# Linear attention of an eight-stage network: one unrolled pipeline instead of a loop, and batch norm sums taken in parts

**Profiler page.** One profiled execution on the slowest core, in us unless ns is written; L12 is line 12 of the kernel. 1 busy time (PEld: TensorE's weight loads), 2 busy tenths in 40 slices (PEclk: granted clock), 3 DMA queues, 4 the chain that ended last, 5 costly groups with the idle time before them and its releaser, 6 DMA issues. The chain is left out here.

```text
span 9817.6 us, 168484 instructions
## 1 busy us (share of the span) xinstructions
PE 9032.9 (92%) x62410; PEld 5326.6 (54%) x62410; DVE 5117.5 (52%) x13004; ACT 4389.2 (45%) x8749; POOL 1285.6 (13%) x1700
## 2 busy tenths in 40 slices
PE   6999999999999998758788759999999999999998
PEld 4555545555544365434564645666666666666665
DVE  2233222222233365545335977777777777777764
ACT  2222222222223275534443645555555555555554
POOL 1111111111100022401000220111111111111110
PEclk7788999999999999859997879999999999999998
DMA  6677797888856502301000014444444444444442
GB/s 167 166 193 197 193 258 208 231 230 211 229 141 164 143 2 50 64 14 37 16 2 5 3 33 111 112 110 109 108 109 109 109 109 108 108 108 108 109 118 63
DMA packets 783514, 1144.95 MB, mean 117 GB/s; under 512 B 132868, under 2 KB 558456, under 8 KB 758872
## 3 DMA queue, kind: packets, MB, share of 16 engines
q1 hardware_dynamic: 731640, 956.00, 39.2%
q0 software_dynamic: 51072, 178.29, 4.9%
HBM read 783.42 MB, written 199.49 MB: 100 GB/s over the span
## 5 line engine op out<-in xcount | busy, mean ns | idle before, releaser
L2771 PE MATMUL pk_kv<-pk_wt,pk_table 128*128 128x384 f32 x8192 | 2978.7, 485 | 0.0
L3164 DVE SCALAR_TENSOR_TENSOR pk_wt<-pk_sc,pk_ex 128x768 f32<-128x768 f32 x2048 | 1956.3, 956 | 1090.6 <-ACT pk_ex L2937 1076.1
L2937 ACT ACTIVATE pk_ex<-pk_sc,pk_shift 128x768 f32<-128x768 f32 x2048 | 1835.1, 900 | 1097.8 <-PE pk_sc L2759 1097.7
L2771 PEld LDWEIGHTS pk_kv<-pk_wt,pk_table 128*128 128x128 f32 x8192 | 1493.2, 189 | 686.1
L657 ACT ACTIVATE ft_vtmp<-ft_pa,ft_conv_b 128x512 f32<-128x512 f32 x512 | 352.3, 688 | 1928.7 <-PE ft_pa L545 1928.7
L538 PE MATMUL ft_pa<-ft_img,ft_conv_w 96*32 96x504 f32 (+1 forms) x9216 | 1118.3, 621 | 1.5 <-DMA ft_img<-ft_acts_scratch 1.5
L2759 PE MATMUL pk_sc<-pk_stack,pk_sel 96*128 96x384 bf16 x4096 | 1008.1, 327 | 1.4 <-DVE pk_wt L3164 1.3
L769 DVE SCALAR_TENSOR_TENSOR ft_anew<-ft_vtmp 128x512 f32<-128x512 f32 x512 | 354.6, 693 | 864.3 <-ACT ft_vtmp L657 817.7
L2759 PEld LDWEIGHTS pk_sc<-pk_stack,pk_sel 96*128 96x128 bf16 x4096 | 376.2, 99 | 576.5 <-issue 313.2
L538 PEld LDWEIGHTS ft_pa<-ft_img,ft_conv_w 96*32 96x32 f32 x9216 | 269.2, 113 | 618.3 <-issue 546.0
L545 PE MATMUL ft_pa<-ft_inv_w,ft_zt 128*128 128x256 f32 x2048 | 601.7, 419 | 0.0
(11 more groups left out here) (480 smaller groups left out, 12334.5 us busy)
## 6 DMA issues: line engine op xcount, KB each, us to landing
ft_img<-ft_acts_scratch SPq DMA_DIRECT2D x1152, 256.0 KB
pk_table<-in_pk_table_dram SPq DMA_DIRECT2D x128, 2048.0 KB, 9.6
pk_stack<-pk_piece SPq DMA_DIRECT2D x3072, 48.0 KB, 2.2
ft_acts_scratch<-ft_anew POOLq DMA_DIRECT2D x192, 512.0 KB, 7.3
ft_img<-in_x_dram SPq DMA_DIRECT2D x128, 432.0 KB
ft_lines_scratch<-ft_y POOLq DMA_DIRECT2D x200, 256.0 KB, 6.2
ft_y<-ft_lines_scratch SPq DMA_DIRECT2D x400, 128.0 KB, 6.4
f_share<-f_share_scratch SPq DMA_DIRECT2D x32, 768.0 KB, 7.8
```

The lines of the kernel that those rows point to most:

```text
L2771: mm = pe.matmul(KV[u][:, 0:TG], table[:, u, 2 * c + k, :], wt[:, g % 3, k, :], start=(c == 0 and k == 0), stop=(c == STEPS - 1 and k == 1))
L2937: act.activation(ex[:, g % 2], SC[g % 2][:, :, 0:TG], ACT.Exp, bias=shift[:]).then_inc(ex_ready, 1)
L3164: dve.scalar_tensor_tensor(wt[:, g % 3], SC[g % 2][:, :, 0:TG], 0.0, ex[:, g % 2], ALU.is_ge, ALU.mult).then_inc(wt_ready, 1)
```

**Starting point.**

| | before |
|---|---|
| device time, median of 3 (lowest to highest) | 9822.56 us (9800.98 to 9827.01) |
| the profiled execution's time | 9819.42 us |
| its span | 9817.6 us |
| granted TensorE clock, mean of the span | 0.923 |
| last instruction of the stage before (POOL on H) ends | 4125.9 us |
| first DVE instruction of this stage starts | 4128.7 us |
| first PE product of this stage starts | 4136.3 us |
| last addition into H starts | 4353.2 us |
| next stage's first instruction starts | 4356.0 us |

**Computes.**

```python
    def _L1_attn_ref(feature, W_qk, b_qk, W_v, b_v, gamma, beta):
        QK = jnp.einsum('bnd,kde->bkne', feature, W_qk) + b_qk[None, :, None, :]
        value = jnp.einsum('bnd,de->bne', feature, W_v) + b_v
        query = QK[:, 0]
        key = QK[:, 1]
        sm = jax.nn.softmax(key, axis=1)
        lam = jnp.einsum('bnd,bne->bde', sm, value)
        mean = jnp.mean(lam, axis=(0, 2), keepdims=True)
        var = jnp.var(lam, axis=(0, 2), keepdims=True)
        bn = (lam - mean) * jax.lax.rsqrt(var + BN_EPS)
        bn = bn * gamma[None, :, None] + beta[None, :, None]
        return jnp.einsum('bnd,bde->bne', query, bn)
```

**Patch.** Loops become straight code, and each engine's order is staggered across neighbouring groups with two buffers for most tiles. Keys and queries come from one product with 128 output rows. The column sums of the exponentials come from a 65th column of ones in the values. The layer norm is done in six batches of 1 to 4 groups, the batch norm sums in six parts that are placed between groups and then merged. Batch norm's scale and shift are applied in five parts, and the output products use two banks. The queries are read in place, without a copy.

```diff
+    BATCHES = ((0, 1), (1, 2), (2, 4), (4, 8), (8, 12), (12, 16))
+    PARTS = ((0, 4), (4, 8), (8, 12), (12, 14), (14, 15), (15, 16))
+    SCALED = ((0, 1), (1, 4), (4, 8), (8, 12), (12, 16))
+    NORM_AT = {0: (3, 3), 1: (3, 2), 2: (4, 2), 3: (4, 1), 4: (4, 1), 5: (4, 1), 6: (5, 2), 7: (5, 1), 8: (5, 1), 9: (5, 1)}
+    ROOT_AT = {-1: 2, 1: 3, 4: 4, 8: 5}
+    PART_AT = {4: (0, 1), 5: (0, 1), 6: (0, 1), 7: (0, 1), 8: (1, 1), 9: (1, 1), 10: (1, 1), 11: (1, 1),
+               12: (2, 2), 13: (2, 2), 14: (3, 4), 15: (4, 4)}
+    NP, MOST = len(PARTS), 16
...
-        start_at_base(nc, [h_done, o_done])
...
+        misc, KQ, VB, EB, LB, OB = psum[0], psum[1:3], psum[3], psum[4], psum[5], psum[6:8]
+        ident, wkq, wv = sb("ident", [128, 128]), sb("wkq", [E + 1, 2 * E]), sb("wv", [E + 1, E])
...
+        xn, xt = sb("xn", [T, S, E + 1]), sb("xt", [E + 1, 2, TG])
+        ek, etok, vtok = sb("ek", [E, 2, G, T]), sb("etok", [T, 2, G, E]), sb("vtok", [T, 2, G, E + 1])
+        top, den = sb("top", [E, G]), sb("den", [128, G])
+        qall, lam, dev = sb("qall", [128, NG, TG]), sb("lam", [128, S, E]), sb("dev", [128, MOST, E])
...
+            def keys_queries(n):
+                pe.wait_ge(xt_ready, n + 1)
+                if n >= 2:
+                    pe.wait_ge(e_in, n - 1)
+                    pe.wait_ge(q_ready, n - 1)
+                pe.matmul(KQ[n % 2][:, 0:TG], wkq[:], xt[:, n % 2, :], start=True, stop=True).then_inc(kq_done, 1)
...
+            def contexts(n):
                 pe.wait_ge(etok_ready, n + 1)
                 pe.wait_ge(v_ready, n + 1)
-                pe.wait_ge(q_ready, n + 1)
+                if n >= 1:
+                    pe.wait_ge(lam_read, n)
                 for s in range(G):
-                    mm = pe.matmul(LB[0:E, E * s:E * s + E], etok[:, s, :], vtok[:, s, :], start=True, stop=True)
+                    mm = pe.matmul(LB[HI, (E + 1) * s:(E + 1) * s + E + 1], etok[:, n % 2, s, :], vtok[:, n % 2, s, :],
+                                   start=True, stop=True, skip_group_check=True)
                 mm.then_inc(lam_done, 1)
-            with pe.Fori(0, NG) as n:
-                pe.wait_ge(bn_ready, 1)
-                pe.wait_ge(qg_ready, n + 1)
-                pe.wait_ge(h_done, BASE + n)
+
+            def output(n):
+                pe.wait_ge(scaled, next(p for p, (first, end) in enumerate(SCALED) if first <= n < end) + 1)
+                if n >= 2:
+                    pe.wait_ge(h_done, n - 1)
                 for s in range(G):
-                    mm = pe.matmul(OB[0:T, E * s:E * s + E], qg[:, T * s:T * s + T],
-                                   lam[:, bass.ds(G * n + s, 1), :], start=True, stop=True)
+                    mm = pe.matmul(OB[n % 2][0:T, E * s:E * s + E], qall[HI, n, T * s:T * s + T], lam[HI, G * n + s, :],
...
+            pe.wait_ge(consts_in, 16 * len(consts))
+            turn(0)
+            keys_queries(0)
+            values(0)
+            turn(1)
+            for i in range(NG):
+                if live(i + 1):
+                    keys_queries(i + 1)
+                turn_keys(i)
+                if live(i + 2):
+                    turn(i + 2)
+                if live(i + 1):
+                    values(i + 1)
+                contexts(i)
+            pe.wait_ge(q_ready, NG)
+            for n in range(NG):
+                output(n)
...
+            deviation(0)
+            copy_turned(0)
+            deviation(1)
+            copy_queries(0)
+            copy_values(0)
+            copy_turned(1)
+            exponential(0)
+            deviation(ROOT_AT[-1])
+            for i in range(NG):
+                if live(i + 1):
+                    copy_queries(i + 1)
+                copy_keys(i)
+                if live(i + 2):
+                    copy_turned(i + 2)
+                if live(i + 1):
+                    copy_values(i + 1)
+                    exponential(i + 1)
+                if i in ROOT_AT:
+                    deviation(ROOT_AT[i])
             act.wait_ge(bvar_ready, 1)
-            act.activation(bn[:, 3:4], bn[:, 2:3], ACT.Sqrt).then_inc(bstd_ready, 1)
-            with act.Fori(0, NG) as n:
-                act.wait_ge(o_done, BASE + n)
-                act.wait_ge(q_ready, NG)
-                act.activation(qg[:], qall[:, bass.ds(n, 1), :].rearrange("p o t -> p (o t)"), ACT.Copy).then_inc(qg_ready, 1)
+            act.activation(bn[HI, 3:4], bn[HI, 2:3], ACT.Sqrt).then_inc(bstd_ready, 1)
...
+            def normalise(b):
+                first, end = G * BATCHES[b][0], G * BATCHES[b][1]
+                m = end - first
+                x, c, q = H[:, first:end, :], xc[:, 0:m], sq[:, 0:m]
+                chain(dve.tensor_reduce(st[:, 0, 0:m], x, AX.X, ALU.add))
+                chain(dve.tensor_scalar(st[:, 0, 0:m], st[:, 0, 0:m], 1.0 / E, None, ALU.mult))
+                yield
+                chain(dve.tensor_tensor(c, x, over(st[:, 0, 0:m], E), ALU.subtract))
+                yield
+                chain(dve.tensor_tensor(q, c, c, ALU.mult))
+                yield
+                chain(dve.tensor_reduce(st[:, 1, 0:m], q, AX.X, ALU.add))
+                dve.tensor_scalar(st[:, 2, 0:m], st[:, 1, 0:m], 1.0 / E, EPS, ALU.mult, ALU.add).then_inc(var_ready, 1)
+                yield
+                dve.wait_ge(std_ready, b + 1)
+                chain(dve.reciprocal(st[:, 1, 0:m], st[:, 3, 0:m]))
+                dve.tensor_tensor(xn[:, first:end, 0:E], c, over(st[:, 1, 0:m], E), ALU.mult).then_inc(xn_ready, 1)
+                dve.wait_ge(xn_ready, b + 1)
+                yield
...
+            def divide(n):
+                dve.wait_ge(lam_done, n + 1)
+                sums = LB[HI, 0:G * (E + 1)].rearrange("p (s e) -> p s e", s=G)
+                chain(dve.reciprocal(den[HI], sums[:, :, E]))
+                dve.tensor_tensor(lam[HI, G * n:G * n + G, :], sums[:, :, 0:E], over(den[HI], E), ALU.mult
+                                  ).then_inc(lam_read, 1)
+                dve.wait_ge(lam_read, n + 1)
+
+            def part_moments(p):
+                first, end = G * PARTS[p][0], G * PARTS[p][1]
+                x = lam[HI, first:end, :].rearrange("p s e -> p (s e)")
+                c = dev[HI, 0:end - first, :].rearrange("p s e -> p (s e)")
+                chain(dve.tensor_reduce(total[HI, p:p + 1], x, AX.X, ALU.add))
+                chain(dve.tensor_scalar(mean[HI, p:p + 1], total[HI, p:p + 1], 1.0 / (E * (end - first)), None, ALU.mult))
+                yield
+                chain(dve.tensor_scalar(c, x, mean[HI, p:p + 1], None, ALU.subtract))
+                yield
+                chain(dve.tensor_tensor(c, c, c, ALU.mult))
+                yield
+                chain(dve.tensor_reduce(spread[HI, 0, p:p + 1], c, AX.X, ALU.add))
+                yield
+
+            chain(dve.memset(xn[:, :, E:E + 1], 1.0))
+            for b in (0, 1):
+                for _ in normalise(b):
+                    pass
+            for k in range(2):
+                chain(dve.memset(vtok[:, k, :, E:E + 1], 1.0))
+            for p, (first, end) in enumerate(PARTS):
+                chain(dve.memset(size[HI, p:p + 1], float(G * E * (end - first))))
+            below_top(0)
+            for _ in normalise(2):
+                pass
+            running, parts = {}, {}
+            for i in range(NG):
+                if i >= 1:
+                    divide(i - 1)
+                if live(i + 1):
+                    below_top(i + 1)
+                if i in NORM_AT:
+                    b, count = NORM_AT[i]
+                    now = running.setdefault(b, normalise(b))
+                    for _ in range(count):
+                        next(now)
+                if i in PART_AT:
+                    p, count = PART_AT[i]
+                    now = parts.setdefault(p, part_moments(p))
+                    for _ in range(count):
+                        next(now)
+            divide(NG - 1)
+            for _ in part_moments(NP - 1):
+                pass
...
+            chain(dve.tensor_reduce(bn[HI, 0:1], total[HI], AX.X, ALU.add))
+            chain(dve.tensor_scalar(bn[HI, 0:1], bn[HI, 0:1], each, None, ALU.mult))
+            chain(dve.tensor_scalar(mean[HI], mean[HI], bn[HI, 0:1], None, ALU.subtract))
+            chain(dve.tensor_tensor(mean[HI], mean[HI], mean[HI], ALU.mult))
+            chain(dve.tensor_tensor(spread[HI, 1], mean[HI], size[HI], ALU.mult))
+            chain(dve.tensor_reduce(bn[HI, 1:2], spread[HI].rearrange("p k n -> p (k n)"), AX.X, ALU.add))
+            dve.tensor_scalar(bn[HI, 2:3], bn[HI, 1:2], each, EPS, ALU.mult, ALU.add).then_inc(bvar_ready, 1)
...
+            chain(dve.tensor_tensor(bn[HI, 6:7], bn[HI, 5:6], bn[HI, 0:1], ALU.mult))
+            chain(dve.tensor_tensor(bn[HI, 7:8], beta[HI], bn[HI, 6:7], ALU.subtract))
+            for first, end in SCALED:
+                part = lam[HI, G * first:G * end, :].rearrange("p s e -> p (s e)")
```

(142 more changed lines are left out.)

**Outcome.** Change in run time: -0.91%.

| | before | after |
|---|---|---|
| median of 5 runs | 9822.56 us | 9724.29 us |
| lowest to highest | 9795.93 to 9831.17 us | 9704.71 to 9761.91 us |
| span of the profiled execution | 9817.6 us | 9708.5 us |
| this stage, first DVE instruction to the next stage's first instruction | 227.3 us | 125.2 us |

The ratio over all runs is 0.9909 with a 95% interval of 0.988 to 0.9938 (the two medians alone give 0.990), so 61 to 118 us were saved of 9822.56. The stage itself is far sharper than the total, whose five runs of one kernel lie up to 57 us apart: it starts at 4126.68 and hands over at 4251.88 us, 125.2 us, against 4128.7 and 4356.0 before, 102.1 us less. The profiled spans differ by 109.1 us; the other 7 us lie ahead of and behind the stage, in code that did not change.

The account below looks back on a forecast made before the run. The prediction took PE's own work to set the stage's pace: 67 us from the loop, less 6, plus 4, 14 and 14 made 93; 7 for the clock made 100 saved, 9722 us, range 9692 to 9752.

Parts of the forecast that it names:

- The whole stage lies on the path: Whole stage of about 228 us: nothing overlaps it, so whatever the change saves there comes off the end.
- PE's own work sets the new loop: Loop over groups: PE's work sets about 5.7 us a group instead of 9.92, saving some 67 us over sixteen groups.
- DVE stays below that: Loop: DVE needs 5.1 us a group, 4.6 less about 0.5 for column sums plus about 1.0 for batch norm parts.
- One product saved by merging keys and queries: Loop, PE: keys and queries share one product, taking 1.54 us off PE's 7.1 us a group.
- Filling the longer pipeline gives back 6 us, missing set-up returns 4: Loop's start: longer fill and two table changes cost about 6 us; missing barrier and tile clearing return about 4.
- Batch norm sums in parts save 14 us: Between last context product and first output: PE's 20.01 us wait shrinks to about 6, 14 us saved.
- Two banks and no copy save 14 us: Output phase: PE runs through at 1.53 us a group instead of 2.42, 16 x 0.88, 14 us saved.
- A fuller PE may lift the clock, 7 us: Whole stage: clock may rise above half, DVE's 5.1 us then sets the group, outputs shrink by up to 12; 7 us added.
- The strongest way to be slower: Loop: fetching straight code stalls engines, 14.1 us a group, loop adds 67 us, 9890 us; slower by over 0.3% had chance 0.02.

**Why the prediction was right, and which terms were off.**

The prediction was 9722 us (9692 to 9752) and the measured median 9724.29. The main cause of the gain is that PE no longer waits between engines in a stage that nothing else overlaps: a group of four samples went from 9.92 to 5.29 us with PE busy 68.28 of 69 us, and with the same work but the groups taken one by one by each engine it took 8.47 us in the mean and the stage 172.3 us instead of 125.2. This order is worth 47.1 of the stage's 102.1 us: some 32 in waits between engines that every group had (7.42 us for an undisturbed group against 5.29), most of the rest in layer norm batches that it hides. In the loop, where 68.6 us were saved, all the rest of the change together gave 22.7.

- *The whole stage lies on the path.* Right: the stage got 102.1 us shorter, and the medians of the whole program lie 98.3 us apart.
- *PE's own work sets the new loop, at 5.7 us a group, and saves 67 us over sixteen groups.* The mechanism is right: with the keys-and-queries product issued twice the group grew by 1.28 us to 6.57, PE being busy 89.00 of 89 us. The size was off: 5.29 instead of 5.7 us, so sixteen groups are worth 74.1. One part is arithmetic: 7.1 us of work less a product of 1.54 is 5.6. The other is that this was busy time recorded with waits in between; in the full stream an instruction starts before its neighbour's row ends. The turn of a group has a row of 0.90 us and the values product starts 0.70 us after it; the values product has 1.43 and the next starts after 1.36.
- *DVE stays below that, at 5.1 us a group.* Right in order and too high: it was busy 52.37 of 69 us, 4.0 us of each 5.29.
- *One product saved by merging keys and queries.* The term was counted as 1.54 us and came to 1.42: keys 1.54 and queries 1.46 before, merged 1.58 from start to start. But merging was not needed for it. As two products on the two halves of the output rows, back to back, they ran beside each other, the first of them also beside the last context products, and the group took 4.99 us, 0.3 less than merged.
- *Filling the longer pipeline gives back 6 us, missing set-up returns 4.* Both nearly right. First product to last context end took 90.2 us against 158.8, 68.6 saved where sixteen groups at the new pace are worth 74.1, so 5.5 went back. The set-up returned 3.2.
- *Batch norm sums in parts save 14 us.* Right: PE's wait between contexts and outputs went from 20.01 to 6.39 us, 13.6 less.
- *Two banks and no copy save 14 us, at 1.53 us an output group.* The mechanism is right, the size low: 16.7 us, at 1.28 us a group, again because rows overlap in a full stream. Straight code alone gave a quarter of a microsecond per output group of it.
- *A fuller PE may lift the clock, 7 us.* This step failed: the granted clock was 0.50, the lower level of 1.2 GHz, in every stretch of the stage. With forty extra products issued ahead of the stage, in the loop or ahead of the outputs the clock did reach 1.00, and each time it fell back to 0.50 once the stage's own products had taken over. The term's 7 us were made up for by the loop coming out 7.1 us better than its term, so the 100 us of the sum against the stage's 102.1 is in part luck; that the medians of the whole program lie within 2.3 us of the forecast, where runs of one kernel lie up to 57 apart, is luck as well.
- *The strongest way to be slower was the fetching of straight code.* It did not come: the kernel before with only its loops written out had a ratio of 1.0003 (0.998 to 1.0027) and 10.0 us a group.

**What to carry to other kernels.**

When every engine of a stage is under three quarters busy and each waits for the next in turn, the prize is the order, not the work: give each engine a neighbouring group's work, and price the new period by the fullest engine, from the starts of its instructions where they run back to back. Straight code by itself was worth some 3 of 102.1 us here; its use is that such an order is easy to write in it. Don't count a higher TensorE clock as a gain because PE gets full: look for a stretch of the same products in the traces that has it.

**What the runs showed of the hardware.**

The granted clock did not follow how full PE was. In this stage it was 0.50 with PE busy 68.28 of 69 us, and in the next stage before the change it was 0.91 with PE busy 34.25 of 40. After forty products of 128x128 by 128 columns it was 1.00, and without any idle time of PE it was back at 0.50 some 6 us into the output products (64x96 by 64 columns). What it is in these products that does not hold the upper level stays open.

The Trainium skill, page "TensorE: Matmul & The Clock Gate", Part 1, has sustained activity of PE release the clock to 2.4 GHz. The extra products agree with it; this stage's own full stream at 0.50 does not, and the measurement decides. Part 4 of the page says that transposes do not bring the upper level. They are two of the five steps of a group here, but the output phase has none and lost the clock too.

Two float32 products of 64 output rows each, one writing the lower and one the upper 64 rows of a bank, overlapped when they were issued one behind the other: starts 0.37 us apart at 0.85 us each. A key row for the lower half likewise started while context products for the upper half of another bank still ran, and the group fell from 5.29 to 4.99 us. A product over all 128 output rows did not start until the contexts were nearly through, 1.06 us after their first.
